# Two groups of transposes moved ahead of the products with ones in a cross-attention loop

**Profile.** How to read it: one execution, slowest core, us unless ns; L and a number is a source line. 1 busy time by engine, 2 the same in 40 slices (tenths; PEclk the granted TensorE clock), 3 DMA queues, 4 the chain that set the end, 5 groups by cost and what they waited for, 6 DMA issues and landing times.

```text
span 574.8 us, 16874 instructions
## 1 busy us (share of the span) xinstructions
PE 490.6 (85%) x5788; PEld 398.2 (69%) x5788; DVE 329.7 (57%) x746; ACT 276.7 (48%) x684; POOL 196.5 (34%) x243
## 2 busy tenths in 40 slices
PE   1689989987867778999976999977899996799995
PEld 1467877765745336999732999943699973399992
DVE  2468777765765785545348455517645534845552
ACT  1277766766656404666211666510366631166650
POOL 8222331330002036405504523521540550452352
PEclk9999999999999988999978999987799999799999
DMA  5100000198000201101120100130110102010015
GB/s 143 31 22 22 21 13 22 27 355 230 4 2 0 63 11 38 36 10 39 45 64 14 42 20 26 39 91 0 36 36 6 39 38 74 14 42 20 24 40 160
DMA packets 30690, 28.11 MB, mean 49 GB/s; under 512 B 4624, under 2 KB 24464, under 8 KB 30608
## 3 DMA queue, kind: packets, MB, share of 16 engines
q1 hardware_dynamic: 26512, 18.62, 11.0%
q0 software_dynamic: 4096, 8.40, 4.6%
HBM read 20.71 MB, written 6.29 MB: 47 GB/s over the span
## 4 chain that ended last, share of the span: by engine, by line
PE 64%; DVE 14%; DMA 6%; issue 6%; ACT 5%; POOL 3%; SPq 1%; DVEq 0%; POOLq 0%; ACTq 0%
PE bank L794 19%; PE bank L807 19%; PE bank L636 6%; PE bank L617 5%; DMA cur<-token_rows 3%; PE bank L595 3%; DVE ohr L1084 2%; DVE ppT L911 2%; DMA ppT<-token_rows,token_i 2%; DMA token_rows<-ysort,token_i 2%; PE bank L589 1%; PE bank L576 1%; PE bank L565 1%; PE bank L783 1%; PE bank L735 1%
## 5 line engine op out<-in xcount | busy, mean ns | idle before, releaser
L1133 DVE SCALAR_TENSOR_TENSOR pp<-pp,bank 128x512 f32<-128x512 f32 x124 | 85.3, 688 | 116.4 <-ACT pp L532 116.4
L807 PE MATMUL bank<-w,pp 128*128 x992 | 134.4, 278 | 3.2 <-DVE pp L1133 3.2
L794 PE MATMUL bank<-vm,ppT 128*128 x992 | 133.8, 278 | 0.0
L807 PEld LDWEIGHTS bank<-w,pp 128*128 128x128 f32 x992 | 120.4, 191 | 5.2 <-issue 4.5
L794 PEld LDWEIGHTS bank<-vm,ppT 128*128 128x128 f32 x992 | 122.0, 194 | 1.4
L532 ACT ACTIVATE pp<-bank 128x512 f32<-128x512 f32 x124 | 74.0, 597 | 83.9 <-PE bank L794 83.9
L523 ACT COPY ppT<-w 128x512 f32 x124 | 75.8, 611 | 60.5 <-DVE piece_tile L1106 59.9
L390 POOL DMA_INDIRECT token_rows<-ysort,token_i x64 | 62.1, 971 | 100.5 <-DVE ysort L1143 91.0
L690 PE MATMUL bank<-trib,onesb 128*128 128x512 bf16 x308 | 81.1, 423 | 0.0
L383 POOL DMA_INDIRECT ppT<-token_rows,token_i x64 | 61.6, 962 | 54.8 <-PE bank L783 33.8
L447 ACT ACTIVATE pp<-bank,nmax 128x128 f32<-128x128 f32 x256 | 67.8, 424 | 0.0
(11 more groups left out here) (182 smaller groups left out, 527.7 us busy)
## 6 DMA issues: line engine op xcount, KB each, us to landing
w<-in_L_ffn_W_dram SPq DMA_DIRECT2D x1, 4096.0 KB, 15.1
cur<-token_rows SPq DMA_DIRECT2D x16, 256.0 KB, 4.0
cx<-in_ctx_dram SPq DMA_DIRECT2D x16, 128.0 KB, 2.3
token_rows<-cur SPq DMA_DIRECT2D x1, 1024.0 KB, 5.1
ppT<-token_rows,token_i POOLq DMA_INDIRECT x64, 2.5
token_rows<-ysort,token_i POOLq DMA_INDIRECT x64, 2.2
out_dram<-xs SPq DMA_DIRECT2D x4, 256.0 KB, 2.7
xs<-in_x_dram SPq DMA_DIRECT2D x1, 768.0 KB, 5.8
```

The source lines that it names most:

```text
L794: last = mm(banks[2 + j % 2][:, c * P:(c + 1) * P], w1_piece[:, j % 2, c * P:(c + 1) * P], xT[:, ds(tile_of[j] * P, P)], start=True, stop= ...
L807: last = mm(banks[6 + j % 2][:, 0:D], hh[:, j % 2, c * P:(c + 1) * P], w2[:, ds(e * FF + c * P, P)], start=(c == 0), stop=(c == FC - 1))
L1133: v.scalar_tensor_tensor(hh[:, j % 2, :], th[:, j % 2, :], 1.0, banks[2 + j % 2][:, :], ALU.add, ALU.mult).then_inc(s["h_ready"], 1)
```

**Starting point.**

| | before |
|---|---|
| time, median of 3 runs (range) | 579.26 us (577.67 to 580.43) |
| the profiled execution: its own time / its span | 576.54 us / 574.8 us |
| TensorE matmul busy (PE) | 490.6 us, 85% of the span |
| VectorE busy (DVE) | 329.7 us, 57% |
| ScalarE busy (ACT) | 276.7 us, 48% |
| mean granted TensorE clock, 20 to 165 us | 1.00 |
| share of PE in the chain of work that ended last | 64% |
| of it at L636 (values) / L617 (transposes) | 6% / 5% of the span |
| share of the L911 copy in that chain | 2% |

**Computes.**

```python
q = (query @ Wq + bq).reshape(b, -1, H, HD).transpose(0, 2, 1, 3)   # b=32, 64 queries, H=16, HD=8
k = (key @ Wk + bk)...                                             # 128 keys
v = (value @ Wv + bv)...
scores = jnp.einsum('bhsd,bhtd->bhst', q, k) / jnp.sqrt(HD)
scores = jnp.where(keep[None, None], scores, neg)
w = jax.nn.softmax(scores, axis=-1)
w = jnp.where(keep[None, None], w, 0)
out = jnp.einsum('bhst,bhtd->bhsd', w, v)
out = out.transpose(0, 2, 1, 3).reshape(b, -1, D)
return out @ Wo + bo
```

**Patch.** In TensorE's order of work for tile t, the transposes of groups 0 and 1 of tile t are issued before `values(t - 1, 1 - u, 1)` instead of behind it. The order of the other engines, the buffers and all waits stay as they are.

```diff
@@ -661,10 +661,10 @@
                     values(t - 1, 1 - u, 0)
                 if t + 3 < NT:
                     transposes_in(t + 3, 1 - u)
+                transpose_probs(t, 0)
+                transpose_probs(t, 1)
                 if not first:
                     values(t - 1, 1 - u, 1)
-                transpose_probs(t, 0)
-                transpose_probs(t, 1)
                 transpose_probs(t, 2)
```

**Predicted.** TensorE was taken to set the pace, its chain leaving it once per steady tile for the DVE copy. Lost overlap 9.0 us, plus bank wait 1.6, minus stalls 1, gave 9.6 us more: 588.8 us, range 585.8 to 591.8.

**After the run.** Run time went up by 1.8%.

The changed kernel takes 589.81 us, median of 10 runs (588.2 to 592.25), against 579.24 us (576.43 to 583.83, 10 runs) for the kernel before: ratio 1.018, 95% interval 1.0149 to 1.0211. It is 10.6 us slower. All ratios in this document leave out executions that took over 1.5% longer than the fastest of their kernel, which count as slow.

A forecast was written before the change was run, and what follows sets the result against it.

The forecast's parts named there:

- The copy of group 0 waits for the products with ones of the preceding tile: DVE copy at L911: it overwrites ppT buffers those products read (wait on od_done), so earlier transposes don't start it earlier.
- What is lost is group 1: TensorE, steady tile: nothing is left to run beside group 0's copy; 0.60 us more per tile, 9.0 us in 15.
- Group 1 also waits for the copy that empties bank 5: Wait at L905: that copy ends at 78.79; some 0.13 us in up to 12 tiles, 1.6 us at most.
- The two terms together: TensorE, steady tile: 3.09 us for groups 0 and 1, products and waiting, plus group 1's wait of some 0.13 us.
- The exponentials are there in time: Exponentials of groups 0 and 1: 8 of 13 from 75.88 on end near 78.0, in time for the transposes.
- The new wait swallows some of the issue stalls: Products on TensorE: the new wait may swallow part of 6.0 us of issue stalls; 1 us taken off.
- The sum: Whole kernel: 9.0 + 1.6 - 1 = 9.6 us slower, predicted 588.8 us.
- The strongest way out: Copies run beside products, group 2's bank is free: 0.24 us gap goes 15 times, 575.7 us; over 0.5% faster given 0.03.

**Why the prediction was right.**

It forecast 588.8 us, 585.8 to 591.8, slower; measured were 589.81 us. The main cause was the one named: the change moved four transposes, those of group 1, out of the time in which the copy of group 0 keeps TensorE waiting, and the copy could not start earlier. TensorE's wait for that copy rose from 0.44 to 0.98 us in each of 15 tiles. Several terms of the sum had other sizes than forecast, and their errors partly cancelled.

- **The copy of group 0 waits for the products with ones of the preceding tile, so issuing its transposes earlier doesn't start it earlier.** Right, and shown. In the changed kernel VectorE was idle for 1.36 us ahead of the copy with its input ready, and TensorE's waits for it rose from 6.6 to 14.6 us in 15 tiles. When the copies got a second buffer under the changed order, so that they no longer waited for those products, the kernel took 576.94 us, level with the kernel before, which took 578.84 us when run beside it (ratio 0.9968, 0.9932 to 1.0004). The same buffer under the old order gave 579.32 us, no difference (ratio 1.0016, 0.9979 to 1.0053). The Trainium skill, Perfetto Trace Analysis, Identifying Performance Opportunities, says that a gap which repeats on the engine that should be saturated can mean too few buffers for the next tile. The traces agree for the changed kernel: the 0.98 us gap of TensorE in each tile went with one more buffer. Under the old order a gap of 0.4 us stood in 14 tiles in spite of that buffer, since the copy's input came last there.
- **What is lost is group 1, which ran beside the copy: 0.60 us per tile, 9.0 us.** Right in kind, a little too large. With group 0 alone moved ahead, and group 1 left beside the copy, the kernel took 577.42 us (ratio 0.9979, 0.9943 to 1.0015), though the copy there waits for the products too. When group 1 didn't also wait for its bank, it was 75.97 - 72.94 = 3.03 us from the start of the eight transposes to group 2, against 2.49 before: 0.54 us per tile, 8.1 us in 15 tiles. TensorE's waits for the copy grew by the same 8.0 us.
- **Group 1 also waits for the copy that empties bank 5, 0.13 us in 12 tiles, 1.6 us.** Right in kind, too small. With this wait taken away, by transposing the inputs between the two halves of the products with values, the transposes of groups 0 and 1 took 1.03 us instead of 1.36: the wait was worth 0.33 us in a tile, 4.0 us in 12. The profile of the changed kernel gives 3.9 us of waits for it, 0.31 us in a steady tile. The kernel without it took 587.73 us, or 586.68 without the longest of five runs, 2 to 3 us less than the changed one and still slower than before (ratio 1.0124, 1.0048 to 1.0201); the halved products cost 0.13 us more in a tile.
- **The two terms together: 3.22 us from the end of the input transposes to group 2.** A little too small; measured were 3.36 us, 0.87 more than before. The 0.14 us are a group of transposes of 0.63 instead of 0.60, products of 1.07 instead of 1.03, and 0.93 instead of 0.86 us from the products' end to group 2.
- **The exponentials are there in time.** This step missed in the last two tiles. With no inputs to transpose and no queries to project, TensorE comes to group 1 sooner, and ScalarE isn't done with it. The chain of waits of the changed kernel in the last tile but one, where ScalarE's exponentials (L447) stand ahead of group 1:

```profile
158.10 0.93 ACT pp L447 x4
...
159.10 0.93 ACT pp L447 x3
...
160.07 0.66 PE bank L617 x4
160.73 1.07 PE bank L636 x64
...
162.74 0.63 PE bank L617 x4
```

  The next group 2, that of the last tile, started at 171.01, 8.27 us on. In the kernel before this last tile took 159.19 - 151.99 = 7.20 us, and its chain went through TensorE. The last two tiles lost 1.18 and 1.07 us, not 0.60 each, 1.05 us more in all than forecast. One tile before them was held up as well: the exponentials ended at 129.46, group 1 started at 129.54, and the tile took 132.17 - 122.85 = 9.32 us and not 9.07.
- **The new wait swallows some of the issue stalls, 1 us.** Too small for these two traces, and its reason is not shown. Two stalls of 0.72 and 0.56 us in the steady tiles before, and one of 0.56 later, are absent after, and the stalls of the loop fell from 7.2 to 2.9 us. But with the second buffer under the changed order the first two were absent as well, though TensorE waited there for only 0.30 us in a steady tile; others of 1.72 to 2.47 us stood behind them, 7.0 us in all. So what the new wait took away of them stays open.
- **The sum, 9.6 us.** Close, with errors on both sides. Starts of group 2 from tile to tile give the sum for the pair of traces before and after: 12 tiles with input transposes at 9.07 - 8.19 = 0.88 (8.19 is the mean of the tiles without a stall), 10.5 us; the next 8.28 - (8.34 - 0.56) = 0.50, its stall set aside; the last two 2.25; 13.3 us together, where the forecast had 10.6. The loop, from the first tile's last exponential to the last group 2, grew from 127.0 to 138.2 us, by 11.2 us, so that stalls and what else differs gave back 2.1 us. It also began 0.64 us later, which the change doesn't touch. The errors, 2.7 us too little for the tiles and 1.1 us too little for the stalls, partly cancelled; that the forecast came within 1.0 us of the median is in part luck.
- **The strongest way out (the copies run beside the products after all, 575.7 us)** did not occur in the changed kernel. It is what the second buffer brought about, at 576.94 us.

**What to carry to other kernels.**

Before work is moved ahead to let a consumer start earlier, look at every wait of the consumer, above all the one for its output buffer: where the last reader of that buffer ends last, an earlier input was worth nothing, and most of what the move took out of the waiting time was paid (0.54 of 0.60 us in a tile). Keep behind the last reader something that needn't wait (moving group 0 alone lost nothing measurable), or give the consumer a second buffer. The Trainium skill, Perfetto Trace Analysis, Matmuls, asks for independent groups of matmuls in different PSUM banks, so that emptying one overlaps the next; here the groups had two banks in both orders, and the overlap was lost to a single SBUF buffer behind them.

**What the runs showed of the hardware.**

- Four transposes took 0.44 us in the chain where they stood between the input transposes and the products (group 0 alone ahead), 0.60 us where the chain went on to the copy of their result (the kernel before), and 0.63 us behind a wait of TensorE. With group 0 alone ahead a tile took 72.40 - 64.27 = 8.13 us, against 8.18 before.
- A copy started 0.02 us after the transposes that released it in the kernel before (71.64 to 71.66), and 0.10 us after the products that released it in the changed one (76.59 to 76.69), where its second wait ended last.
- While the expert weights were loading, TensorE in the changed kernel had an issue stall of 1.93 us that ended at 135.69. From 137.5 to 138.6 us the granted clock was 0.50, its lower level of 1.2 GHz, and four transposes took 1.04 us there and not 0.59. The kernel before had stalls of 1.16 and 3.15 us in the same tile, and its granted clock stayed at 1.00 from 122 to 142 us. That tile was longer than a steady one by 4.9 us after and 5.0 us before, so it adds nothing to the difference. The windows of the changed kernel, PE busy, PEld, DVE, ACT, POOL, then the granted clock, the DMA share and GB/s:

```profile
132.00:138.00 6.00, 3.90 (x43) 2.92 (x44) 2.40 (x6) 1.22 (x3) 2.42 (x4) 0.72 1.06 314
138.00:142.00 4.00, 4.00 (x69) 3.60 (x71) 1.90 (x5) 2.84 (x10) 0.00 (x0) 0.57 1.06 291
```

- Issue stalls of 0.4 to 0.8 us stood near 79 and 96 us in the kernel before, in the one with group 0 ahead and in the order before with the second buffer, and were absent in the changed kernel and in the changed order with the second buffer. What causes them was not tried.
